# Feeding two node tables by groups of seven tiles, and six stages between two edge passes made one

**Profile.** How to read it: one execution, slowest core, us unless ns; L and a number is a source line. 1 busy time by engine, 2 the same in 40 slices (tenths; PEclk the granted TensorE clock), 3 DMA queues, 4 the chain that set the end, 5 groups by cost and what they waited for, 6 DMA issues and landing times. The chain is left out here.

```text
span 9121.8 us, 93516 instructions
## 1 busy us (share of the span) xinstructions
PE 5350.0 (59%) x20514; PEld 4015.9 (44%) x20515; DVE 3698.8 (41%) x8718; ACT 3320.9 (36%) x7876; POOL 4679.3 (51%) x4918
## 2 busy tenths in 40 slices
PE   3689646555434454689623333456666465667796
PEld 2556434434333343466523333344445344445564
DVE  7634455555720000354400000455555455555644
ACT  0333233333243333345323333233433333334553
POOL 5023265555256666224166666566664666664143
PEclk8689867777667777779755555577777767767698
DMA  1322133333223333121211111233333333332213
GB/s 53 157 80 76 59 98 91 92 92 90 71 80 93 92 94 92 47 96 63 85 24 23 23 23 22 79 97 91 93 94 83 85 97 89 93 92 80 93 63 124
DMA packets 395121, 723.22 MB, mean 79 GB/s; under 512 B 117205, under 2 KB 252471, under 8 KB 391603
## 3 DMA queue, kind: packets, MB, share of 16 engines
q0 software_dynamic: 210544, 509.17, 20.4%
q1 hardware_dynamic: 177622, 201.65, 6.9%
q10 hardware_dynamic: 6508, 8.01, 0.2%
HBM read 600.76 MB, written 123.53 MB: 79 GB/s over the span
## 5 line engine op out<-in xcount | busy, mean ns | idle before, releaser
L769 POOL DMA_INDIRECT g_rows<-table,src_idx x2352 | 2237.1, 951 | 1298.7 <-issue 669.8
L1044 PE MATMUL g_p_win<-g_rows,g_hot 128*128 128x264 f32 (+1 forms) x4704 | 1531.8, 484 | 40.9 <-issue 30.4
L1044 PEld LDWEIGHTS g_p_win<-g_rows,g_hot 128*128 128x128 f32 x4704 | 1089.7, 243 | 300.2 <-issue 68.4
L934 ACT ACTIVATE g_hot<-iota,near 128x128 f32<-128x128 f32 x2352 | 721.8, 388 | 1017.7 <-DMA f_own<-table 392.2
L769 POOL DMA_INDIRECT gcnp_rows<-table,src_idx x784 | 745.7, 951 | 367.0 <-issue 228.5
L769 POOL DMA_INDIRECT g2p_rows<-rows,src_idx x784 | 746.7, 952 | 363.5 <-issue 228.8
L850 DVE TENSOR_TENSOR g_rows<-g_rows,g_p_w 128x1792 f32<-128x1792 f32 x336 | 679.0, 2021 | 43.9 <-issue 14.2
L1058 PE MATMUL g_p_f<-ones 1*128 1x4 f32 (+1 forms) x336 | 84.9, 321 | 781.1 <-issue 365.5
L857 DVE TENSOR_TENSOR agg<-agg,g2p_p_out 128x256 f32 x112 | 42.1, 417 | 1104.0 <-PE g2p_p_out L1006 649.2
L1006 PE MATMUL gcnp_p_out<-gcnp_win,gcnp_moved 128*128 128x64 f32 x224 | 62.1, 433 | 722.9 <-ACT gcnp_win L968 621.8
L857 DVE TENSOR_TENSOR agg<-agg,gcnp_p_out 128x64 f32 x112 | 20.3, 221 | 1116.1 <-PE gcnp_p_out L1006 794.5
(11 more groups left out here) (816 smaller groups left out, 11199.7 us busy)
## 6 DMA issues: line engine op xcount, KB each, us to landing
g_rows<-table,src_idx POOLq DMA_INDIRECT x2352
c_row<-back SPq DMA_DIRECT2D x35, 896.0 KB, 11.5
back<-agg SPq DMA_DIRECT2D x7, 1792.0 KB, 34.3
g_inj<-inject SPq DMA_DIRECT2D x56, 224.0 KB
g2p_rows<-rows,src_idx POOLq DMA_INDIRECT x784
rows<-r_row SPq DMA_DIRECT2D x98, 128.0 KB
gcnp_rows<-table,src_idx POOLq DMA_INDIRECT x784
table<-agg SPq DMA_DIRECT2D x24, 520.0 KB
```

The lines of the kernel that those rows point to most:

```text
L769: gp.indirect_dma_start(rows[:, s, j, 0:width + H], None, table, bass.IndirectOffsetOnAxis(g.src_idx[:, at:at + 1], 0)).then_inc(got[s], 16)
L934: last = nc.scalar.activation(hot[:, j, :], g.iota[:, :], ACT.Square, scale=-1.0, bias=g.near[:, bass.ds(c * J + j, 1)])
L1044: last = nc.tensor.matmul(p_win[:, 0:W], hot[:, j, :], rows[:, s, j, :], start=(j == 0), stop=(j == J - 1))
```

**Old kernel.**

| | us |
|---|---|
| median of 3 runs | 9114.82 |
| the profiled execution, its own time | 9123.57 |
| its span in the profile | 9121.8 |

**Reference program.**

```python
x = x + L0_gnn(_layernorm(x), edge_weight, src, dst)
x = x + L0_ffn(_layernorm(x))        # one expert per node
x = x + L1_gnn(_layernorm(x), ...)   # attention over edges, 8 heads
x = x + L1_ffn(_layernorm(x))        # x @ weight.T + bias
x = x + L2_gnn(_layernorm(x), ...)   # sum of neighbours, linear layer, batch norm
x = x + L2_ffn(_layernorm(x))        # two experts per node
x = x + L3_gnn(_layernorm(x), ...)   # 64-wide graph convolution, then two attention layers
x = x + L3_ffn(_layernorm(x))

def _layernorm(x, axis=-1, eps=1e-05):
    m = jnp.mean(x, axis=axis, keepdims=True)
    v = jnp.var(x, axis=axis, keepdims=True)
    return (x - m) / jnp.sqrt(v + eps)
```

**Modification.** The `combine` phases behind `L0_ffn` and `L2_ffn` go; their additions and statistics stand in the table phases (`Combining`). VectorE adds the rows of group n+1 tile by tile and measures them between the products of group n that it takes; behind each group it folds the statistics of these 7 tiles (`GroupNorms`: 6 small operations, a root on ScalarE, 2 more), where one fold of all 49 stood before. The product pipeline (`FedProducts`) keeps its order but is written out without loops. The six phases of the second place become `linear_layer`: GpSimd scales a node's own row and adds it to `x`, VectorE scales the sums and adds them, measures, folds, takes the product onto `x`, and measures and folds again, all by groups; ScalarE writes the second pass's rows 11 tiles behind. The bias is one more row of the product on TensorE instead of an addition on GpSimd.

```diff
+class GroupNorms:
+    def __init__(self, nc, g, ph, tag="g"):
+        self.nc, self.g = nc, g
+        self.stats = ph.sb(f"{tag}_stats", [P, NT, 6])
+        self.mean, self.var, self.std, self.gap, self.eps = (ph.sb(f"{tag}_{n}", [P, NT]) for n in ("mean", "var", "std", "gap", "eps"))
+        self.measured, self.varied, self.rooted, self.fitted = (ph.sem(f"{tag}_{n}") for n in ("measured", "varied", "rooted", "fitted"))
+    def start(self, dv):
+        self.first, self.second = Chain(dv, self.varied), Chain(dv, self.fitted)
+        self.first.do(self.nc.vector.memset(self.eps[:, :], LN_EPS))
+    def tile(self, i):
+        self.nc.vector.bn_stats(self.stats[:, i, :], self.g.x[:, i, :]).then_inc(self.measured, 1)
+    def spread(self, dv, n):
+        V, of, do = self.nc.vector, slice(n * GROUP, (n + 1) * GROUP), self.first.do
+        stats, mean, var, gap = self.stats[:, of, :], self.mean[:, of], self.var[:, of], self.gap[:, of]
+        dv.wait_ge(self.measured, GROUP * (n + 1))
+        do(V.tensor_tensor(mean, stats[:, :, 1], stats[:, :, 4], ALU.add), wait=False)
+        do(V.tensor_tensor(gap, stats[:, :, 1], stats[:, :, 4], ALU.subtract), wait=False)
+        do(V.tensor_tensor(var, stats[:, :, 2], stats[:, :, 5], ALU.add))
+        do(V.tensor_scalar(mean, mean, 0.5, None, ALU.mult), wait=False)
+        do(V.scalar_tensor_tensor(out=gap, in0=gap, scalar=0.25, in1=gap, op0=ALU.mult, op1=ALU.mult))
+        do(V.scalar_tensor_tensor(out=var, in0=var, scalar=1.0 / D, in1=gap, op0=ALU.mult, op1=ALU.add))
+    def root(self, ac, n):
+        of = slice(n * GROUP, (n + 1) * GROUP)
+        ac.wait_ge(self.varied, 1 + 6 * (n + 1))
+        self.nc.scalar.activation(self.std[:, of], self.var[:, of], ACT.Sqrt, bias=self.eps[:, 0:1]).then_inc(self.rooted, 1)
+    def fit(self, dv, n):
+        V, g, of, do = self.nc.vector, self.g, slice(n * GROUP, (n + 1) * GROUP), self.second.do
+        dv.wait_ge(self.rooted, n + 1)
+        do(V.reciprocal(g.rstd[:, of], self.std[:, of]))
+        do(V.scalar_tensor_tensor(out=g.shift[:, of], in0=self.mean[:, of], scalar=-1.0, in1=g.rstd[:, of], op0=ALU.mult, op1=ALU.mult))
+    def wait_fit(self, eng, n):
+        eng.wait_ge(self.fitted, 2 * (n + 1))
...
+def ahead_of_all(n, first, second):
+    first(0, 0)
+    for i in range(n):
+        if i + 1 < n:
+            first(i + 1, (i + 1) % 2)
+        second(i, i % 2)
...
+class FedProducts(Products):
+    def __init__(self, nc, g, ph, cols, norms):
+        super().__init__(nc, g, ph, 2, P, cols, True)
+        self.norms = norms
+    def scalar(self, ac, before=None, behind=None):
+        nc, norms = self.nc, self.norms
+        def normalise(i, s):
+            if before is not None:
+                before(i)
+            if i % GROUP == 0:
+                norms.root(ac, i // GROUP)
+                norms.wait_fit(ac, i // GROUP)
+            if i >= 2:
+                ac.wait_ge(self.turned, i - 1)
+            normalised(nc, self.g, self.xn[:, s, :], i).then_inc(self.normal, 1)
+        def copy(i, s):
+            ac.wait_ge(self.turned, i + 1)
+            if i >= 2:
+                ac.wait_ge(self.multiplied, i - 1)
+            nc.scalar.activation(self.xt[:, s, :, :], self.p_x[s][:, :, :], ACT.Identity).then_inc(self.copied, 1)
+            if behind is not None:
+                behind(i)
+        ahead_of_all(NT, normalise, copy)
...
+        def multiply(i, s):
+            pe.wait_ge(self.copied, i + 1)
+            if i >= 2:
+                pe.wait_ge(self.taken, i - 1)
+            for b in range(2):
+                last = nc.tensor.matmul(self.out[s][:, :], self.xt[:, s, b, :], rhs[:, b, :], start=(b == 0), stop=(b == 1 and row is None))
+            if row is not None:
+                last = nc.tensor.matmul(self.out[s][:, :], self.g.ones[0:1, :], row[0:1, :], start=False, stop=True)
+            last.then_inc(self.multiplied, 1)
+        ahead_of_all(NT, turn, multiply)
...
...
-def gat_table(nc, g, name, w, a_left, a_right, heads, din, out_in, table, inject, from_x):
+def ahead_of_all(n, first, second):
...
-        prod = Products(nc, g, ph, KB, kp, cols, from_x)
+        fed = weights is not None
+        feed = Combining(nc, g, ph, weights) if fed else None
+        prod = FedProducts(nc, g, ph, cols, feed.norms) if fed else Products(nc, g, ph, KB, kp, cols, from_x)
...
+                    if fed and n + 3 < NG:
+                        feed.load(sp, n + 3)
+                    sp.wait_ge(prod.taken, GROUP * n + GROUP + ahead_by)
                     sp.dma_start(table[bass.ds(n * GROUP * P, GROUP * P), :].rearrange("(t p) d -> p t d", p=P), row[:, s, :, 0:D + H]).then_inc(stored[s], 16)
...
+                def take_tile(n, s, u):
+                    dv.wait_ge(prod.multiplied, n * GROUP + u + 1 + ahead_by)
+                    nc.vector.tensor_copy(row[:, s, u, :], prod.out[(s * GROUP + u) % 2][:, :]).then_inc(prod.taken, 1)
+                if fed:
+                    def take_fed(i):
+                        n, u = divmod(i, GROUP)
...
-def gat_finish(nc, g, name, table, heads, eps):
...
+def linear_layer(nc, g, name, table, heads, eps, w, bias, rows):
+    H, C, NG = heads, D // heads, NT // GROUP
     with Phase(nc, name) as ph:
         own = ph.sb("own", [P, 2, GROUP, D])
...
+        total, inv, share = (ph.sb(n, [P, NT, H]) for n in ("total", "inv", "share"))
+        w_in, wt, bias_row = ph.sb("w_in", [P, 2, D]), ph.sb("wt", [P, 2, D]), ph.sb("bias_row", [1, D])
+        p_w = ph.ps("p_w", [P, 4, P])
+        first, second = GroupNorms(nc, g, ph, "a"), GroupNorms(nc, g, ph, "b")
+        prod = FedProducts(nc, g, ph, D, first)
+        seq, w_loaded, bias_loaded, turned, placed = (ph.sem(n) for n in ("seq", "w_loaded", "bias_loaded", "w_turned", "w_placed"))
+        shared, own_scaled, own_added, scaled, added, made, stored = (
+            ph.sem(n) for n in ("shared", "own_scaled", "own_added", "scaled", "added", "made", "stored"))
         loaded = [ph.sem(f"loaded{s}") for s in range(2)]
+        heads_of = lambda t: t.rearrange("p a (h c) -> p a h c", h=H)
+        wide = lambda t: t.unsqueeze(3).to_broadcast([P, GROUP, H, C])
+        of = lambda n: slice(n * GROUP, (n + 1) * GROUP)
         with nc.Block() as block:
             @block.sync
             def _(sp):
...
+                def load(n):
+                    sp.dma_start(own[:, n % 2, :, :], table[n * GROUP * P:(n + 1) * GROUP * P, 0:D].rearrange("(t p) d -> p t d", p=P)).then_inc(loaded[n % 2], 16)
+                load(0)
+                sp.dma_start(w_in[:, :, :], w.rearrange("(b p) n -> p b n", p=P)).then_inc(w_loaded, 16)
+                sp.dma_start(bias_row[:, :], bias.rearrange("(o n) -> o n", o=1)).then_inc(bias_loaded, 16)
+                load(1)
+                for n in range(NG):
+                    if n + 2 < NG:
+                        sp.wait_ge(own_added, n + 1)
+                        load(n + 2)
                     if n >= 2:
...
+                        sp.wait_ge(made, GROUP * (n - 1))
+                        sp.dma_start(rows[(n - 2) * GROUP * P:(n - 1) * GROUP * P, :].rearrange("(t p) d -> p t d", p=P), g.agg[:, of(n - 2), 0:D]).then_inc(stored, 16)
+                for n in range(NG - 2, NG):
+                    sp.wait_ge(made, GROUP * (n + 1))
+                    sp.dma_start(rows[n * GROUP * P:(n + 1) * GROUP * P, :].rearrange("(t p) d -> p t d", p=P), g.agg[:, of(n), 0:D]).then_inc(stored, 16)
+                sp.wait_ge(stored, 16 * NG)
+            @block.gpsimd
+            def _(gp):
+                G = nc.gpsimd
+                gp.wait_ge(shared, 1)
+                for n in range(NG):
+                    o, x = own[:, n % 2, :, :], g.x[:, of(n), :]
+                    gp.wait_ge(loaded[n % 2], 16 * (n // 2 + 1))
+                    G.tensor_tensor(heads_of(o), heads_of(o), wide(share[:, of(n), :]), ALU.mult).then_inc(own_scaled, 1)
+                    gp.wait_ge(own_scaled, n + 1)
+                    G.tensor_tensor(x, x, o, ALU.add).then_inc(own_added, 1)
             @block.vector
             def _(dv):
+                V = nc.vector
                 ch = Chain(dv, seq)
                 weights, selfs = g.agg[:, :, D:D + H], g.agg[:, :, D + H:D + 2 * H]
...
+                ch.do(V.tensor_tensor(selfs, selfs, g.no_edges[:, :].unsqueeze(2).to_broadcast([P, NT, H]), ALU.add))
+                ch.do(V.tensor_tensor(total[:, :, :], weights, selfs, ALU.add))
+                ch.do(V.tensor_scalar(total[:, :, :], total[:, :, :], eps, None, ALU.add))
+                ch.do(V.reciprocal(inv[:, :, :], total[:, :, :]))
+                ch.do(V.tensor_tensor(share[:, :, :], selfs, inv[:, :, :], ALU.mult))
+                V.sem_inc(shared, 1)
+                first.start(dv)
+                second.start(dv)
+                def scale(n):
+                    sums = g.agg[:, of(n), 0:D]
```

(237 more changed lines are left out.)

40 lines of the change are left out of this document (6 added, 34 removed).

**Predicted.** The prediction took VectorE to bound the three changed places once their phases overlap. Minus 20 (table behind L0_ffn), minus 20 (merged stage) and minus 17 us (table behind L2_ffn) sum to minus 57, giving 9058 us, range 9030 to 9095.

**Outcome.** The kernel needs nearly the same time, 0.25% more.

The change made the kernel slower. The median went from 9114.75 to 9138.5 us (15 runs each), ratio 1.0025, 95% interval 1.0017 to 1.0033; 9058 us had been forecast. The profiled execution of the changed kernel took 9139.3 us, its span is 9137.5 us, and the mean granted clock is 0.710 (0.715 before).

The account below looks back on a forecast made before the run.

Parts of the forecast that it names:

- The table behind `L0_ffn`, minus 20 us: Node table of L1_gnn with the row additions: 10 weights, 8 first group, 78 six groups, 20 end; 116 against 141 us.
- The 6 us added for a falling clock: Table behind L0_ffn: 6 us taken off the gain because TensorE's clock falls after gaps and makes its tiles dearer.
- The table behind `L2_ffn`, minus 17 us: Last table: 8 us first loads, 57 + 14 VectorE, 16 folds, 10 drains, 9 last group and tail; 114 against 131.
- the folds were priced at 2.3 us each: Each group's fold of 7-tile statistics on VectorE, estimated at 2.3 us, where one takes 2.7 whatever its width.
- The merged stage, minus 20 us: Six phases between the two tables made one: 160 us forecast against 180.
- VectorE becomes the limit: All three places: with phases overlaid, VectorE's work stays and sets the length; barriers and separate TensorE time go.
- The merged stage's length of 160 us: Merged six phases: 20 us before the first group is fed, 118 of VectorE, 22 of last products and rows.
- The strongest way to the other side, TensorE at half clock: First two stages set by TensorE at half clock, plus 34 and plus 25 us, third minus 15: 9159 us; slower 0.06.

**Why the prediction was wrong.**

The main cause is one instruction of the merged stage. The bias had been added by GpSimd; the change makes it a matmul with one row of 128 in use behind every tile's product. With it TensorE's granted clock stayed at 0.50 (1.2 GHz) for the whole stage, though inside each group of seven tiles TensorE worked without a pause: 3.47 us a tile, 172.6 us of work in a stage of 247.1, where the separate product stage before ran at 0.96 with 56.9 us. The same matmul spread over 128 rows brought the clock to 0.77 in the mean, the stage to 189.8 us and the kernel to 9085.6 us (ratio to the kernel before 0.9958, where the changed kernel has 1.0025). The one-row matmul put alone into the old kernel, whose product stage has no borders or pauses, took that stage from 63 to 170 us at a clock of 0.50.

The Trainium skill, "TensorE: Matmul & The Clock Gate", Part 1, says that the gate goes by how busy TensorE has been and opens under sustained work. Here the measurement decides: with the one-row matmul in the old kernel TensorE was busy in 169.85 of 170 us and stayed at 1.2 GHz. Why a single row does this no run shows, and numbers of rows between 1 and 128 were not tried.

Point by point:

- *The table behind `L0_ffn`, minus 20 us: right.* It went from 141.3 to 117.1 us, minus 24.2. Its terms came out too: the first group's statistics were folded after 16 us (18 had been forecast), six groups took 78.3 (78) and the last group with the tail 22.7 (20). The 6 us added for a falling clock were not needed: the granted clock was 0.81 in it, 0.74 before. That VectorE would be the limit is not borne out: it was busy for 66.3 us and TensorE for 73.0, so neither filled the 117.
- *The table behind `L2_ffn`, minus 17 us: right in direction, somewhat too small.* It went from 131.5 to 108.2 us, minus 23.3, though its clock stayed at 0.50 as before. VectorE was the busier engine as forecast, with 75.2 us against 59.8 of TensorE, but 87 had been put down for it: the folds were priced at 2.3 us each, from one fold of 49 columns that was taken to cost 2.7 us whatever its width, and a fold of 7 columns undisturbed takes 1.6. With the old six stages put back and only these two tables changed, the kernel took 9069.3 us against 9121.6, ratio 0.9935 (0.9918 to 0.9951).
- *The merged stage, minus 20 us: wrong, it was plus 66.7.* The step that failed is "VectorE becomes the limit": the sum had no price for the bias matmul, which the change puts on TensorE, neither for its own time nor for what it does to the clock. In its place TensorE at 1.2 GHz became the limit, and VectorE waited 94.8 us for products. A bias matmul over all rows costs 17 us against none (189.8 and 172.8 us); that it uses a single row costs 57 more (247.1 and 189.8 us).
- *The merged stage's length of 160 us (20 for the entry, 118 of VectorE's work, 22 at the end).* Without the bias matmul it was 172.8 us: 38.2, 118.6 and 16.0. The middle term met its number by luck: VectorE's whole work was 134.0 us, and only 99.8 of them lay in these 118.6 us. The entry took nearly twice its price, mostly because VectorE's two-input operations stood still beside GpSimd's. With GpSimd held back until the first fold was done (measured with the 128-row bias) the entry took 21.1 us in place of 37.7, and the stage was only 3.4 us shorter: most of the delay moved into the groups. So the entry was mis-sized, but putting it right buys little as long as GpSimd has the same work to do beside the groups.
- *The strongest way to the other side, TensorE at half clock: it came true in one stage of two, and too small.* It was argued from the table behind `L2_ffn`, whose product has 64 columns and which ran at 0.50. The clock was to be low in the first table and in the merged stage; in the first it was 0.81 in the mean, against 0.74 over the same two phases before. The merged stage was priced at plus 25 us in that case, without the bias matmul, and came out at plus 66.7: TensorE's work was 172.6 us, and 38 us of entry stood ahead of its first tile and 25 us between the start of the last tile and the end.

Together: minus 24.2, plus 66.7 and minus 23.3 us make plus 19.2 by one trace of each kernel, against a measured 23.75 in the medians.

**What to carry to other kernels.**

Before a small addition is moved onto TensorE as a one-row matmul, price the clock of the whole stage and not only the instruction: here it made a stage of 173 us one of 247. If a matmul must carry it, spread it over all rows (value divided by 128, matrix of ones), or leave it with an engine that has room, which was not tried in the merged stage; even the full-height matmul cost 17 us here. And when several stages are merged, read each part by itself: two of three parts of this change gained 47 us together, which the third gave back, and more.

**What the runs showed of the hardware that was not expected.**

- A stage in which TensorE was busy for 169.85 of 170 us stayed at a granted clock of 0.50 when about a third of its work (1.22 of 3.47 us a tile) was a one-row matmul. In the merged stage it was 0.50 with the one-row matmul and, with the same number of matmuls over 128 rows, 0.85 from the first tile to the last, in spite of pauses. The single row saved no time either: at 0.50 an instruction of the one-row matmul took 0.71 us in the mean, one of the 128-row product 0.64, both of 256 columns.
- VectorE operations with two inputs in SBUF stood still while GpSimd ran an operation with two inputs: 7-column operations took up to 3.92 us in place of 0.15 to 0.17, and additions of 1,792 columns up to 5.7 in place of 2.02. Statistics with one input (`bn_stats`) kept their 0.41 us beside GpSimd. The Trainium skill, "SBUF — State Buffer", section "Who interferes with whom", describes it as a pair of ports that VectorE and GpSimd share, which the first to start holds for its whole instruction, and says that a VectorE instruction with two inputs in SBUF contends with a GpSimd instruction that reads SBUF; the trace agrees, since VectorE's stretched 7-column operations end within 0.1 us of GpSimd's.
- A fold of statistics 7 columns wide, undisturbed by GpSimd, took 1.6 us, root included, against 2.7 us for 49 columns in the kernel before; 2.3 had been estimated.
